# Writing anew the order in which two token streams are merged on four engines

## What was changed

The four strings are replaced. Every string keeps its length and the number of each of its characters, so all instructions stay, and with them their order within a stream; only the interleaving differs. The orders were drawn up with a duration of the attention's value products (`values_of_four`, eight matmul instructions for four groups) that is taken from the trace.

```diff
 ORDER = {
     "PE": (
-        "010000100100001010110110110110100101001111101000011110100001010010010010001110001001110111011111"
-        "010010000101100010111001111010101000001100111101101111"
+        "100001000100010011101101110010100101001111101000011110100001010000010100011101001011011101011111"
+        "010010000101110001001101111010011000001010111111001111"
     ),
     "Pool": (
-        "v0v1uvukkkkvkuvku0kvlkk1lc010101"
+        "cvk01vuvvvukkvkuk0kukk1ll0k10101"
     ),
     "DVE": (
-        "0001011010k1001000011111100000000011011110100101000000100111011111111110000000111110110000100101"
-        "1111r10000000001111100a1a10aa0110aa0aabbabb1100b1b1b1b0000b11011011101011101"
+        "000k10110100101100010111100000000011011101011000100000010011111111111110000000111110110000001011"
+        "1111r1000000000111a1100a1100a110a0ababaabba0110bb110b10b010b1010111101101101"
     ),
     "Act": (
-        "01ik0g01u10u000000u1101111u101000101101100110100111000000100001101111111010000000100111111001100"
-        "10010101110111011"
+        "10kig001uu10u000001011110u1100100101101100111000111000000100010111011111010000000100111010111010"
+        "01010101110110111"
     ),
 }
```

## The program it belongs to

```python
x = x + tanh(g_xattn[0]) * xattn0(layernorm(x), ctx)   # 16 heads, 4 groups, then a projection Wc, bc
x = x + tanh(g_ffn[0])   * ffn0(layernorm(x))          # silu(x Wg) * (x Wu), 2 largest of each 4 kept, then W_down
x = x + tanh(g_xattn[1]) * xattn1(layernorm(x), ctx)   # 32 heads, 8 groups, no projection
x = x + tanh(g_ffn[1])   * moe1(layernorm(x))          # 8 experts, top 2, and one shared expert
```

## Baseline

| | value |
|---|---|
| time, median of 3 runs | 111.86 us (111.82 to 112.15) |
| the profiled execution | 111.51 us, span 110.0 us on its slowest core (core 4) |
| spans of the 8 cores | 107.1 to 110.0 us |
| mean granted TensorE clock | 0.953 on core 4, 0.969 to 0.998 on the others |
| busy on core 4 | PE 90.7 us (82%), DVE 68.1 (62%), ACT 60.5 (55%), POOL 30.9 (28%) |
| chain that ended last | PE 60%, ACT 14%, issue 13%, DVE 9% |
| ScalarE table loads | 6, 7.7 us |

### One profiled run, no edit

One profiled execution on the slowest core, in us unless ns is written; L12 is line 12 of the kernel. 1 busy time (PEld: TensorE's weight loads), 2 busy tenths in 40 slices (PEclk: granted clock), 3 DMA queues, 4 the chain that ended last, 5 costly groups with the idle time before them and its releaser, 6 DMA issues.

```text
span 110.0 us, 1967 instructions; the slowest of 8 cores (107.1 to 110.0 us)
## 1 busy us (share of the span) xinstructions
PE 90.7 (82%) x487; PEld 64.3 (58%) x490; DVE 68.1 (62%) x190; ACT 60.5 (55%) x118; POOL 30.9 (28%) x48
## 2 busy tenths in 40 slices
PE   3995897895898698969969899887849939999990
PEld 1343664461786575858626445333748929988990
DVE  3389895405409999885679974271474558647551
ACT  2334767787184335423324978856763795475610
POOL 2050399995992570002020000001007041000000
PEclk9999859999999999999999999999975996799999
DMA  1989996000039999600000000000000000000002
GB/s 41 228 186 171 273 386 227 6 0 3 0 74 350 424 402 405 124 0 0 3 0 0 0 0 6 0 0 0 0 0 0 3 3 0 6 0 0 0 0 95
DMA packets 4778, 9.39 MB, mean 85 GB/s; under 512 B 272, under 2 KB 3904, under 8 KB 4512
## 3 DMA queue, kind: packets, MB, share of 16 engines
q0 software_dynamic: 1888, 4.87, 15.2%
q1 hardware_dynamic: 2624, 4.14, 14.2%
q10 hardware_dynamic: 256, 0.27, 0.7%
HBM read 6.58 MB, written 0.26 MB: 62 GB/s over the span
## 4 chain that ended last, share of the span: by engine, by line
PE 60%; ACT 14%; issue 13%; DVE 9%; DVEq 0%; ACTq 0%
PE bank L549 9%; PE bank L561 9%; PE bank L540 8%; PE bank L569 6%; PE bank L652 6%; PE bank L641 5%; ACT pt L443 5%; PE bank L556 4%; PE bank L629 3%; ACT L373 3%; PE bank L593 3%; PE bank L551 2%; PE bank L614 2%; PE bank L783 1%; ACT qt L432 1%
## 5 line engine op out<-in xcount | busy, mean ns | idle before, releaser
L891 DVE TENSOR_REDUCE mx<-bank 128x4 fp32r<-128x512 f32 x24 | 15.3, 685 | 5.9 <-PE bank L629 5.9
L341 POOL TENSOR_TENSOR rs<-ve,neg_half 128x1 f32<-128x1 f32 x8 | 4.8, 594 | 47.2 <-DVE ve L861 47.2
L443 ACT ACTIVATE pt<-bank 128x512 f32<-128x512 f32 x24 | 12.6, 604 | 3.0 <-PE bank L641 3.0
L540 PE MATMUL bank<-zeros 128*128 128x512 bf16 x33 | 12.0, 477 | 1.9 <-DVE zeros L824 1.9
L569 PE MATMUL bank<-cst,hid 128*128 128x128 f32 x42 | 7.2, 283 | 5.5 <-DVE hid L1072 3.9
L629 PE MATMUL bank<-k,qt 96*128 96x256 f32 (+1 forms) x32 | 9.9, 389 | 2.1 <-DVE qt L884 1.4
L641 PE MATMUL bank<-qt,k 100*128 100x512 f32 (+1 forms) x24 | 10.7, 502 | 1.2 <-ACT pt L443 0.7
L332 POOL TENSOR_TENSOR up_lo<-staged,up_hi 128x1024 fp32r<-128x1024 f32 x4 | 9.5, 2363 | 6.0 <-ACT up_hi L402 6.0
L549 PE MATMUL bank<-w_r,at_hi 128*128 128x352 f32 x32 | 10.0, 400 | 0.0
L561 PE MATMUL bank<-w_r,at_lo 128*128 128x352 f32 x32 | 9.3, 377 | 0.0
L569 PEld LDWEIGHTS bank<-cst,hid 128*128 128x128 f32 x42 | 4.8, 142 | 7.5 <-issue 7.2
(11 more groups left out here) (118 smaller groups left out, 182.3 us busy)
## 6 DMA issues: line engine op xcount, KB each, us to landing
w_r<-in_w POOLq DMA_DIRECT2D x1, 3168.0 KB, 10.5
staged<-in_w_up SPq DMA_DIRECT2D x4, 512.0 KB, 10.9
w_r<-in_w POOLq DMA_DIRECT2D x1, 1536.0 KB, 7.5
down_f<-in_w_down SPq DMA_DIRECT2D x2, 512.0 KB, 11.9
x<-in_x SPq DMA_DIRECT2D x2, 128.0 KB, 3.2
wc_f<-in_wc_t SPq DMA_DIRECT2D x1, 256.0 KB, 5.8
out<-x SPq DMA_DIRECT2D x2, 128.0 KB, 1.7
par<-in_params SPq DMA_DIRECT2D x1, 206.0 KB, 4.8
```

The costliest lines, as they stand in the source:

```text
L443: act.activation(pt[b][:, g, :], score_bank(b, SLOT_OF[L][SCORES, g])[:, :], ACT.Exp, scale=float(HD[L]) ** -0.5).then_inc(q["exp"], 1)
L540: pe.matmul(bank[:, :], zeros[:, 0:P], zeros[:, :], start=True, stop=True)
L891: dve.tensor_reduce(mx[b][:, t, own * part:own * (part + 1), 0:ng], s, AX.X, ALU.max, negate=True)\
```

## On the chip

The kernel now needs 0.7% more time.

The changed kernel took 112.56 us (median of 13 runs, 111.96 to 113.89); the kernel before, run beside it, took 111.91 us (13 runs). The ratio is 1.007, with a 95% interval of 1.0044 to 1.0095: about 0.8 us slower.

What follows compares the result with a forecast made beforehand. TensorE was taken to bound the kernel, busy 90.7 of 110.0 us, so only its idle time could change. Terms of 0.4 - 0.4 - 0.4 gave -0.4 us: 111.5 us, range 110.2 to 112.9.

Steps and rivals of the forecast that it cites:

- faster: Whole kernel: faster by over 0.3%, chance 0.45, against 0.2 for within 0.3% and 0.35 for slower.
- The loss at the start: Start, layer 0: early key split delays first queries by up to 1.9 us; most comes back, 0.4 us stays.
- The prediction's other case: Late stream 0 queries delay both streams by the full 1.9 us, filled waits return 0.8: 113.0 us; slower had 0.35.
- The early silu: Middle, stream 0's first silu: table load beside gate products; about 0.7 of 1.28 us comes back, before the comparison's 0.3.
- comparisons put ahead of `xn` of stream 1: Middle, VectorE: a comparison ahead of stream 1's xn takes some 0.3 us of the silu's gain.
- The value products: Layer 0 attention: two more steps of stream 1 fill a wait for exponentials, gaining 0.4 us of 2.9 us waits.
- The weight roundings: Start, ScalarE: third weight rounding now between the two maxima rows, counted within the 0.4 us loss that stays.
- The tail, counted as zero: Shared expert's hidden tile: two longest waits, 3.9 us, hang on router, logarithm and table load, which keep their place; nothing counted.

## Afterwards

### Why the prediction was right or wrong

The prediction expected a change from 111.86 to 111.5 us and gave 0.45 to "faster". The measured time, 112.56 us against 111.91 us beside it (ratio 1.007, 1.0044 to 1.0095), lies inside the predicted range of 110.2 to 112.9 us, but on the other side. The main cause is the key split of layer 0 (the low parts of the keys and four masked key tiles, 1.9 us of VectorE). It was moved on VectorE ahead of `ve` of stream 0, the one small value from which the reciprocal root of its layer norm is taken. Three pairs of kernels differ in nothing but its place, with GpSimd's wait for it where that had to move too. Moved ahead alone in the kernel before, it made the time 1.52% longer (0.53 to 2.51%). Put back in the changed kernel, it brought the ratio to before from 1.007 down to 1.0004 (0.9956 to 1.0051). With two weight roundings of ScalarE also put back, the ratio is 1.0050 (0.9991 to 1.0110) with the split late and 1.0163 (1.0108 to 1.0218) with it early. The intervals of the second and the third pair just overlap, but the mean span of a core goes the same way in all three, by 2.7, 0.9 and 1.3 us.

In the terms of the prediction, core 4 (the slowest before, with two falls of the clock near the end in both traces) lost 1.84 us up to its first exponentials, won 0.60 us up to the last ones and 0.64 us behind them, and came out 0.60 us later. The prediction had 0.4 us lost, 0.8 us won and nothing behind.

**The loss at the start: the step that failed.** The prediction saw this loss and sized it at 0.4 us, on the ground that VectorE had to do the same work before the second half of the queries could be copied anyway, so that most of 1.9 us would come back. It did not. On core 4 `ve` was written at 7.39 us instead of 5.13, the first query products started 2.19 us later and the first exponentials 1.84 us later. The argument counted only VectorE's busy time. But `ve` starts a chain across four engines: the root on GpSimd, the normalised queries on VectorE, their rounding on ScalarE, the products on TensorE. Before, the key split ran on VectorE while TensorE turned the queries; afterwards this overlap was gone and TensorE waited 3.22 us. VectorE also stood idle for 0.47 us, because the constants that the split needs landed only after the statistics of stream 0 were done. The prediction's other case, the late queries passed on in full and only 0.8 us given back, for 113.0 us, had the delay right; it should have been the likeliest one. It too had no term for the clock.

**The clock kept the lost time from coming back.** After the 3.22 us gap the clock was granted at its lower level (1.2 GHz), 0.53 in the stretch from 16.4 to 18.4 us of core 4 where it had been 0.97. The low stretch lasted 7 to 10 us on all eight cores, instead of 3 to 4 us on seven and none on one. In those 2.00 us TensorE had no idle time left in which to catch up. What that costs shows between cores with equally late queries. With six more products on zeros ahead of the queries (22 instead of 16), six cores kept a low stretch and needed 8.2 us from the first query products to the first exponentials. Of the two that stayed at the full clock, one needed 6.84 us, and the other 8.20 us, because ScalarE waited 1.74 us for a weight to land. With the key split alone moved ahead, two cores turned their first queries at the same time (10.47 and 10.45 us). The one with a low stretch of 3 us started its exponentials at 17.38 us, the one with 7 us at 18.43 us, and the difference was still 1.15 us at the last addition. On the first of these two, 1.75 of 2.62 us of delay had come back, as the prediction argued; on the other nothing had. So 1.0 to 1.4 us of the late exponentials is an estimate of what the longer low stretch costs a core whose weights have landed. The six products did not make the kernel faster (ratio 1.0104, 1.0060 to 1.0148), but six cores with the slowest among them kept the low stretch, so this does not clear the clock; no run kept it up on all cores. A low clock by itself is not enough either: the kernel before with six fewer products had the gap ahead of queries that were on time; its mean clock from 8 to 16 us fell from 0.79 to 0.58 on core 1, whose span stayed 107.7 us, and its time was 112.16 us against 112.03. There the exponentials started 0.4 us later behind the queries as a mean of the cores.

**The early silu: load right, gain passed on to nobody.** The prediction put 0.7 us on a table load that can run early, beside the gate products of TensorE, instead of behind a copy of stream 1. The load did run there. From the first exponentials to the first silu all cores took 15.5 to 15.9 us before and 13.1 to 13.7 after, which is more than was forecast. On core 4 that turned a lag of 1.84 us into a lead of 0.59 us. But the lead was stream 0's alone. What held up the residual of stream 1 was no longer the silu: VectorE's product of gate and up (L942) now waited 2.57 us for TensorE's up product, and the residual came 0.32 us later than before (33.88 against 33.56 us), not 0.7 earlier. From the first silu to the last group of exponentials core 4 took 43.06 us instead of 41.23, so 1.83 us of the 2.43 was lost again; the other seven cores took 43.1 instead of 41.2 us too. From the first exponentials to the last group the new orders win 0.60 us on core 4 and about 0.3 us as a mean of the eight cores (56.5 instead of 56.8 us), where the prediction had put 0.8. The prediction's 0.3 us for comparisons put ahead of `xn` of stream 1 was about right: between the residual and `xn` 0.37 us was added (1.92 us instead of 1.55).

**The value products.** The prediction put 0.4 us on the wait of the value products that two more steps of the other stream now fill. On core 4 all their waits fell from 2.9 us to 1.0, and those of layer 0 from 1.8 to 0.6, so the new orders do what they were drawn up for. What part of this reached the end was not isolated.

**The weight roundings: wrong sign.** The prediction counted the third rounding of weights on ScalarE, put between the two maxima rows of stream 0, as a part of the loss. It has two sides. With the key split back in its place, ScalarE waited up to 2.7 us in its order for one weight, and the first exponentials came 0.8 us later than before on a core with equally early queries (core 2: 17.3 us instead of 16.5, queries at 7.79 and 7.85 us). But the rounding is then gone from between the two streams' exponentials. With the key split and two roundings put back, the stretch from the first to the last group of exponentials takes 57.0 us as a mean of the cores instead of 56.5, so the small gain of the middle is gone, and with the two roundings alone put back the changed kernel became slower, 1.0163 instead of 1.007. The early roundings were a gain in these runs. The starts up to the first silu show only 0.3 us of it; where the rest of that 0.9% arises is open.

**The tail, counted as zero.** From the last group of exponentials to the last addition core 4 needed 33.59 us instead of 34.23, 0.64 us less. The two longest waits of TensorE there are still 3.9 us together, as the prediction said. Which of the moved steps gave the 0.64 us was not tried.

**The slowest core hides much of it.** Over the runs behind the ratios the span of a core, averaged over the eight, rose from 108.46 to 110.11 us, but the span of the slowest of the eight only from 110.45 to 111.0 us (medians). Before, most cores had a mean clock of 0.984 or more, and the time was set by the one or two that had 0.953 or less. Afterwards nearly all stand at 0.953 or 0.938. At an equal mean clock of 0.953 the spans are about the same, 110.13 us before (45 cores) and 109.92 after (39 cores); but in the traces this mean stands for two falls near the end before, and for a long low stretch at the start and one late fall after. Part of the lost clock is late in the kernel, where all eight cores of the trace after show a fall that begins between 83 and 85 us and two of before one at 81 to 83 us. Why the new orders bring it on so regularly stays open, and with it a part of the rise of the mean.

### What to carry to other kernels

When work moves forward in one engine's order, ask first which chain across engines starts behind it, and charge that chain with the full duration of the work and with the arrival of its inputs. That the engine has to do the work anyway gives time back only if the engines behind it have slack left to catch up. A gap that it opens on TensorE can take that slack away by a lower clock, so look at the granted clock of the stage behind the gap too. In an order without slack, a step that waits for a load belongs where its engine would idle anyway. An experiment that is meant to keep the clock up has to be read core by core, by whether it did. When the time is that of the slowest of several cores, compare one core with itself, at an equal number of falls of the clock, before a difference is put down to the code.

### What the runs showed of the hardware

A lower clock on TensorE was almost free where its work was not late. In the kernel before with fewer warm-up products, 0.58 instead of 0.79 over eight microseconds at the start left the span of core 1 at 107.7 us. With late queries it was not: with the key split alone moved ahead, a clock of 0.50 instead of 0.96 from 14 to 18 us went with exponentials 1.05 us later on two cores whose queries started together. The record of the granted clock can miss a low stretch: on core 5 of the kernel before with fewer warm-up products it reads 1.00 up to 18 us, while the eight products that turn the queries take 1.51 and 1.43 us, as at the lower level elsewhere, and 0.87 us at the higher. The duration of a product that recurs is a check on it. Near the end a low clock costs as well: in the trace of the kernel before, core 4 (clock 0.953, two late falls) has a span of 110.0 us and core 1 (0.984, none) 107.7 us, with their last exponentials starting together at 73.2 us, which puts a late fall at about 1.1 us each.

Within one kernel the spans of the cores follow the mean clock closely. In the runs of the kernel before, cores at a mean clock of 1.00, 0.984, 0.969, 0.953 and 0.938 have mean spans of 106.75, 107.92, 109.18, 110.13 and 111.14 us. Between kernels an equal mean clock does not mean an equal span: with the key split alone moved ahead, cores at 0.953 have a mean span of 111.63 us (9 cores) instead of 110.13. So the measured time of these kernels is mostly that of the core with the lowest clock, and a change of 0.3% needs many runs to be seen.
